# Reordered sums, loads and casts, and filling products in the routing stage of a graph and expert kernel

### Which function is being tuned?

```python
xn = _layernorm(x)
# graph part
h = sigmoid(xn @ wenc.T + benc)
h2 = h @ conv_weight
agg = segment_sum(h2[src] * edge_weight[:, None], dst, num_segments=N)
gnn = (agg + h @ lin_weight.T) @ wdec.T + bdec
# mixer: Q, K, V = _ln(xn @ W + b); phi = tanh(. @ Wf + bf) + 1
a = _ln(out, ga, ba)
mix = a + (gelu(a @ W1 + b1) @ W2 + b2) + xn
x = x + gnn + mix
# experts
xf = _layernorm(x)
scores = softmax(xf @ router_w + router_b)
G, idx = top_k(scores.T, 256)
toks = xf[idx]
h1 = relu(einsum('ekh,ehf->ekf', toks, w1) + b1)
eo = einsum('ekf,efh->ekh', h1, w2) + b2
y = zeros_like(xf).at[idx.reshape(-1)].add((eo * G[..., None]).reshape(-1, H))
return x + y
```

### What was edited?

Five moves. (1) VectorE makes the low rows of a visit in the visit's own step, behind that step's bias sum and around its norm, no longer at the end of the step before. (2) The first wdec load is issued in step T - 1 ahead of chunk loads, no longer in step T behind them. (3) In the FQ pass the tile loads and casts of pair 1 go ahead of the loads and casts of chunks 0 and 1, and TensorE enters the left loop behind its last group of products of pair 0. (4) The cast and the subtraction of the last weight chunk go behind the gelu of tile 0; TensorE waits for that chunk only before the products that read it. (5) TensorE does filling products, whose result nobody reads, at nine places from the end of the last tile to the first expert. Line numbers of after are those of the diff's right side.

```diff
@@ -555,24 +555,28 @@
                     sp.wait_ge(side_turned, KD + t - 1)
                 sp.dma_start(ho_in[t % 2].bitcast(F32), hout_d[t * P:(t + 1) * P, :]).then_inc(side_loaded[t % 2], 16)
 
+            def load_wdec(q):
+                if q == 0:
+                    sp.wait_ge(edge_step, LEFT_READY)
+                    sp.wait_ge(h_turned, T)
+                else:
+                    sp.wait_ge(side_turned, q)
+                sp.dma_start(wd_in, wdec[q * P:(q + 1) * P, :]).then_inc(side_loaded[q % 2], 16)
+
             def load_row(to, v):
                 sp.dma_start(to, v.partition_broadcast(P)).then_inc(row_loaded, 16)
 
             for n in range(NS):
                 load_raw(n + 2)
+                if n == T - 1:
+                    load_wdec(0)
                 for c in range(KD, KD * NP):
                     if slot_of_load(c) == n:
                         load_chunk(c)
                 if n % T == 1 and n // T + 1 < NP - 1:
                     load_bias(n // T + 1)
-                if T <= n < T + KD:
-                    q = n - T
-                    if q == 0:
-                        sp.wait_ge(edge_step, LEFT_READY)
-                        sp.wait_ge(h_turned, T)
-                    else:
-                        sp.wait_ge(side_turned, q)
-                    sp.dma_start(wd_in, wdec[q * P:(q + 1) * P, :]).then_inc(side_loaded[q % 2], 16)
+                if T < n < T + KD:
+                    load_wdec(n - T)
                 if n >= V0:
                     t = n - V0
                     if t == 0:
@@ -594,10 +598,13 @@
                 if i > 1:
                     load_hout(3 * i - 4)
                 load_raw(NS + 2 * i + 2)
-                if i < 2:
-                    for c in (2 * i, 2 * i + 1):
+                if i == 1:
+                    for c in (2, 3):
                         load_chunk(KD * NP + c)
                 load_raw(NS + 2 * i + 3)
+                if i == 0:
+                    for c in (0, 1):
+                        load_chunk(KD * NP + c)
                 if i == 0:
                     sp.wait_ge(acc_read, NS)
                     sp.dma_start(beta_v, betav.partition_broadcast(P)).then_inc(gv_loaded, 16)
@@ -1097,8 +1104,8 @@
                                   iota_f[:, :].unsqueeze(1).to_broadcast([P, S, P]),
                                   rel.unsqueeze(2).to_broadcast([P, S, P]), ALU.is_equal).then_inc(vis_oh, 1)
 
-            def rows_low(v):
-                for k in range(S):
+            def rows_low(v, ks):
+                for k in ks:
                     c = S * v + k
                     dve.wait_ge(row_hi, c + 1)
                     dve.scalar_tensor_tensor(rows_at(v, k), rows_at(v, k).bitcast(F32), w_t[:, c:c + 1],
@@ -1304,8 +1311,13 @@
                         softmax_part(1)
                     if n == V0 + 1:
                         softmax_part(4)
+                    ahead = 2 if kind_of(q) in NORMS else S
+                    if visit_at(n) is not None:
+                        rows_low(visit_at(n), range(ahead))
                     if kind_of(q) in NORMS:
                         step_norm(q)
+                    if visit_at(n) is not None:
+                        rows_low(visit_at(n), range(ahead, S))
                 if visit_at(n + 1) is not None:
                     visit_onehot(visit_at(n + 1))
                 for c in range(KD, KD * NP):
@@ -1323,8 +1335,6 @@
                     left_table()
                 if n == T + 1:
                     finish_qprobe()
-                if visit_at(n + 1) is not None:
-                    rows_low(visit_at(n + 1))
             def plus_ones(i, half):
                 dve.wait_ge(tanh_done, T + KD * i + 4 * half + 4)
                 if by_k(i):
@@ -1447,6 +1457,8 @@
                 unless_first(dve, t, s4_ready, t)
                 dve.tensor_tensor(z1, mB[:, 0:MLP], b1_row, ALU.add).then_inc(z1_ready, 1)
                 def gelu_low():
+                    if isinstance(t, int) and t == 0:
+                        tail_low(NCH - 1)
                     dve.wait_ge(g_hi, t + 1)
                     dve.tensor_tensor(hlo_all[:, :], mB[:, :], hh_all[:, :].bitcast(F32), ALU.subtract).then_inc(g_lo, 1)
 
@@ -1496,7 +1508,7 @@
                 for half in range(2):
                     plus_ones(i, half)
                 if i == NQ - 1:
-                    for c in (9, 10, 11):
+                    for c in (9, 10):
                         tail_low(KD * NP + c)
 
             for i in range(NQ):
@@ -1990,6 +2002,8 @@
             def fin_step(t, u):
                 act.wait_ge(z1_ready, t + 1)
                 act.activation(z1, z1, ACT.Gelu).then_inc(gelu_ready, 1)
+                if isinstance(t, int) and t == 0:
+                    tail_high(NCH - 1)
                 act.wait_ge(s4_ready, t + 1)
                 unless_first(act, t, fin_ready, t)
                 act.copy(hh_all[:, :], mB[:, :]).then_inc(g_hi, 1)
@@ -2010,10 +2024,10 @@
                 unless_first(act, t, s7_ready, t)
                 act.copy(xfT, tp[:, :]).then_inc(xfT_ready, 1)
 
+            for h in range(2):
+                pair_high(1, h)
             tail_high(C0)
             tail_high(C0 + 1)
-            for h in range(2):
-                pair_high(1, h)
             for n in range(KD):
                 pair_tanh(0, n)
             pair_store(0)
@@ -2446,13 +2460,15 @@
                 if not is_last(t, T):
                     turn_gelu()
                 if isinstance(t, int) and t == 0:
-                    pe.wait_ge(w_split, UH + NCH)
+                    pe.wait_ge(w_split, UH + NCH - 1)
                 pe.wait_ge(ho_split, t + 1)
                 unless_first(pe, t, x2_ready, t)
                 for h in range(2):
                     if h == 1 and is_last(t, T):
                         turn_gelu()
                     for k in range(KE):
+                        if isinstance(t, int) and t == 0 and (h, k) == (0, KE - 1):
+                            pe.wait_ge(w_split, UH + NCH)
                         xk = slice(k * P, (k + 1) * P)
                         wk = slice(k * D + h * D // 2, k * D + (h + 1) * D // 2)
                         to = acc[1][:, h * D // 2:(h + 1) * D // 2]
@@ -2505,7 +2521,7 @@
                 if i == 0:
                     if n == 3:
                         kv_step(T - 1)
-                    if n == 6:
+                    if n == KD - 1:
                         left_visits()
                 elif i < NQ - 1:
                     if n in (0, 3, 6) and (i, n) != (1, 0):
@@ -2551,13 +2567,21 @@
                         last.then_inc(fq_sum, 1)
                     between(i, n)
 
+            def keep_clock(n):
+                for m in range(n):
+                    pe.matmul(acc[0][:, 0:P], ident[:, :], ones[:, :], start=True, stop=True)
+
             for i in range(NQ):
                 fq_pair(i)
             pe.wait_ge(w_split, UH + KD * NP + KE)
             pe.wait_ge(side_copied, KD + T)
             final_turns(pe, fin_step)
+            pe.wait_ge(o_ready, T)
+            keep_clock(18)
             turn_xf(T - 1)
+            keep_clock(4)
             route_logits(T - 1)
+            keep_clock(9)
 
 
             pe.wait_ge(rt_dve, RT_WIDE)
@@ -2569,8 +2593,10 @@
             pe.wait_ge(g_lo, T)
             pe.wait_ge(tri_ready, 3)
             for b in range(NB):
+                keep_clock(8)
                 pe.wait_ge(rt_dve, RT_REACHED[b])
                 pe.matmul(mB[:, 0:1], blk, reached[:, b:b + 1], start=True, stop=True).then_inc(rt_pe, 1)
+            keep_clock(3)
             pe.wait_ge(rt_dve, RT_LIMIT)
             pe.transpose(mA[:, 256:256 + P], lim_row, ident[:, :]).then_inc(rt_pe, 1)
             pe.wait_ge(rt_dve, RT_MARKS)
@@ -2624,10 +2650,13 @@
                         last = pe.matmul(to, relu_lo[:, xk], hi, start=False, stop=k == FMLP - 1)
                 last.then_inc(down_done, 1)
 
+            keep_clock(5)
             for e in range(2):
                 lists(e)
+            keep_clock(8)
             for h in range(2):
                 turn_tokens(0, h)
+            keep_clock(8)
             for e in range(NX):
                 pe.wait_ge(tok_lo, 2 * e + 2)
                 pe.wait_ge(mw_lo, 8 * e + 4)
```

### Where does the old version spend its time?

One profiled execution on the slowest core, in us unless ns is written; L12 is line 12 of the kernel. 1 busy time (PEld: TensorE's weight loads), 2 busy tenths in 40 slices (PEclk: granted clock), 3 DMA queues, 4 the chain that ended last, 5 costly groups with the idle time before them and its releaser, 6 DMA issues. The chain is left out here.

```text
span 1404.3 us, 19528 instructions
## 1 busy us (share of the span) xinstructions
PE 1305.5 (93%) x7151; PEld 1129.6 (80%) x7151; DVE 835.6 (60%) x1784; ACT 597.5 (43%) x909; POOL 445.7 (32%) x344
## 2 busy tenths in 40 slices
PE   5999999999999999999999799899999837999996
PEld 4788777777888888888888799788888637999985
DVE  5774488765676535465535223676777466667572
ACT  3333356564655545554323222423232212555562
POOL 1000256653655556666523212021121101121211
PEclk9999999999999999999999899999999956999998
DMA  7443567676777766676835464432422115788883
GB/s 213 164 161 134 173 187 204 187 195 221 227 228 204 230 184 184 181 237 195 226 111 181 148 212 156 142 126 76 134 84 99 63 54 210 215 249 270 233 265 59
DMA packets 85007, 246.45 MB, mean 175 GB/s; under 512 B 16715, under 2 KB 31402, under 8 KB 84924
## 3 DMA queue, kind: packets, MB, share of 16 engines
q1 hardware_dynamic: 46588, 138.31, 29.6%
q0 software_dynamic: 20912, 69.79, 20.7%
q10 hardware_dynamic: 17424, 37.25, 7.3%
HBM read 181.38 MB, written 63.93 MB: 175 GB/s over the span
## 5 line engine op out<-in xcount | busy, mean ns | idle before, releaser
L2354 PE MATMUL acc<-W,xh_all 128*128 128x512 f32 x640 | 255.9, 400 | 0.0
L2355 PE MATMUL acc<-W,xh_all 128*128 128x512 f32 x640 | 251.0, 392 | 0.0
L770 POOL DMA_INDIRECT W<-h_d,edge_cols x170 | 167.6, 986 | 185.9 <-PE mB L2254 142.6
L2357 PE MATMUL acc<-W,xl_all 128*128 128x512 f32 x640 | 198.6, 392 | 0.0
L1104 DVE SCALAR_TENSOR_TENSOR W<-W,edge_cols 128x500 fp32r<-128x500 f32 x170 | 114.2, 736 | 119.9 <-ACT W L1854 119.7
L1854 ACT ACTIVATE W<-W,edge_cols 128x500 fp32r<-128x500 f32 x170 | 106.6, 703 | 136.4 <-PE mB L2254 132.9
L759 POOL TENSOR_TENSOR xl_all<-raw,xh_all 128x1024 fp32r<-128x1024 f32 x40 | 96.1, 2403 | 207.0 <-ACT xh_all L1790 206.4
L2357 PEld LDWEIGHTS acc<-W,xl_all 128*128 128x128 f32 x640 | 120.9, 189 | 26.0
L2354 PEld LDWEIGHTS acc<-W,xh_all 128*128 128x128 f32 x640 | 120.9, 189 | 24.4 <-issue 0.5
L2355 PEld LDWEIGHTS acc<-W,xh_all 128*128 128x128 f32 x640 | 121.2, 189 | 23.7
L2608 PE MATMUL acc<-xh_all,W 128*128 128x256 f32 x256 | 75.7, 296 | 2.4 <-DVE xl_all L1629 2.4
(11 more groups left out here) (431 smaller groups left out, 3322.9 us busy)
## 6 DMA issues: line engine op xcount, KB each, us to landing
wraw<-in_L_ffn_w_dram SPq DMA_DIRECT2D x32, 512.0 KB
raw<-xT_d SPq DMA_DIRECT2D x30, 512.0 KB, 4.7
za<-in_L_ffn_w_dram SPq DMA_DIRECT2D x16, 512.0 KB
zn<-in_L_ffn_w_dram SPq DMA_DIRECT2D x16, 512.0 KB
xT_d<-ot ACTq DMA_DIRECT2D x10, 512.0 KB, 2.6
qT_d<-ot ACTq DMA_DIRECT2D x10, 512.0 KB, 5.5
kT_d<-ot ACTq DMA_DIRECT2D x10, 512.0 KB, 4.2
raw<-kT_d SPq DMA_DIRECT2D x10, 512.0 KB, 4.5
```

The source lines that it names most:

```text
L770: nc.gpsimd.indirect_dma_start(rows_at(v, k).bitcast(F32), None, h2_d[:, :], bass.IndirectOffsetOnAxis(ap=src_t[:, c:c + 1].bitcast(U32), ...
L2354: pe.matmul(to, xh[u][:, xk], slot_hi(s, 512 * h, 512 * h + 512), start=k == 0, stop=False)
L2355: pe.matmul(to, xh[u][:, xk], slot_lo(s, 512 * h, 512 * h + 512), start=False, stop=False)
L2357: last = pe.matmul(to, xl[u][:, xk], slot_hi(s, 512 * h, 512 * h + 512), start=False, stop=k == KD - 1)
```

### How fast was the old version?

| what | value |
|---|---|
| median of 3 runs | 1404.8 us (1403.34 to 1405.14) |
| profiled execution, its own time | 1405.98 us |
| its span in the profile | 1404.3 us |
| TensorE busy | 1305.5 us (93%) |
| VectorE busy | 835.6 us (60%) |
| ScalarE busy | 597.5 us (43%) |
| GpSimd busy | 445.7 us (32%) |
| mean granted TensorE clock | 0.958 of full speed |

### What was predicted before the run?

TensorE, busy 93% of the span, was taken to set the time, so waits removed come off the end: 6 + 5.9 + 7.5 + 2.5 + 6 = 27.9 us, less a fifth 22.5, giving 1382.0 us, range 1372.0 to 1393.0.

### Faster or slower?

The edit saved 1.8% of the run time.

| | before | after |
|---|---|---|
| median, runs of one comparison | 1404.97 us (1403.34 to 1405.76) | 1379.45 us (1377.74 to 1379.86) |
| span of the profiled execution | 1404.3 us | 1378.2 us |
| mean granted clock | 0.958 | 0.987 |
| TensorE busy | 93% | 96% |

The kernel became faster: the ratio is 0.9818 (95% interval 0.9804 to 0.9832), 25.5 us. Moves 2, 3 and 5 brought time, as the kernel is slower with each of them undone; move 4, the gelu's, did by the records only, and the low rows, move 1, lost 4.5 us.

What follows compares the result with a forecast made beforehand.

Steps and rivals of the forecast that it cites:

- a fifth for waits behind these ones: Whole kernel: the summed gain of 27.9 us is cut to 22.5 us for waits that come up behind the removed ones.
- Bias sum ahead of the low rows: In the passes: the turning of zn finds the bias sum ready, so 6 of its 6.7 us wait go.
- way to the other side: Rounds, lists, turns, visits: clock stays 0.50 despite fillers, late low rows hold up visits; 1410 us, chance of slower 0.03.
- wdec load sooner: In the passes: the wdec load leaves before two chunk loads, so its whole wait of 5.9 us goes.
- Left loop: Wait for the gathered row, 11.2 us: loop starts 4 to 5 us sooner, about 3 us of products precede; 7.5 off.
- Gelu of tile 0 ahead of the last chunk: Tile 0: the gelu no longer follows the last chunk's cast and subtraction, so 2.5 of 4.1 us go.
- Routing: From routing to the first expert: filling products mostly hold the clock, at 0.50 before; 6 of some 8 us won.

### Why was the prediction right on the sum and wrong on one of its terms?

The forecast was 1382.0 us, the time is 1379.45. The mechanism held in the main in four of the five moves and failed in one. That the sum came so near is in part luck. The failed term missed by 10.5 us and the gelu's by 1.4; the three others were too small by 1.3, 4.3 and 2.6 us, which makes good 8.2 of that. The 3.7 us that are left lie within the 5.4 us that were taken off as a fifth for waits behind these ones (a full fifth of 27.9 would leave 22.3 and not 22.5). The main cause of the gain is that TensorE no longer waits in two places for a single small transfer (the left loop's row, wdec) and no longer works at half clock from the last tile to the first expert. The moves undone one at a time cost 11.8 us (order of the left loop), 7.2 us (wdec load) and 8.6 us (filling products), 27.6 in all; the low rows take 4.5 back and the gelu brings 1.1 by the records, which makes 24.2 of the 25.5 us measured. These differences come from ratios to before and are each good to some 3 us. What is said by the records compares the start of the same product of TensorE in two traces.

- **Bias sum ahead of the low rows, forecast 6 us won: this step failed.** It read the 6.7 us that TensorE waits for zn, the normed tile that it turns, as caused by the bias sum that stands behind the low rows of a visit. With the sum ahead of them the wait is 7.5 us, and with this move alone taken back 7.7. The sum does start sooner: in the step shown below 0.14 us behind TensorE's last product in place of 1.43. Yet zn ends 7.19 us behind that product, and ended 7.10 before. The reason lies in GpSimd. In each visit it issues five gathers and then the subtraction of the tile's low part, 2.4 us long; and a VectorE instruction with two inputs, in the chain to zn, ends only when that subtraction ends, whenever the sum was. In 16 of the 30 norms after, and in 20 of 30 before, it is held so, and each time it ends 0.02 or 0.03 us behind the subtraction. VectorE's timeline, after (the third line is a one-column instruction that takes 0.22 us when nothing holds it):

```profile
285.83 1.22 DVE L1185 SCALAR_TENSOR_TENSOR za<-acc,bias 128x1024 f32<-128x1024 f32 x1 [3.01 <-PE acc L2371]
...
289.35 2.49 DVE L1199 SCALAR_TENSOR_TENSOR lns<-lns 128x1 f32<-128x1 f32 x1
...
292.07 0.81 DVE L1202 TENSOR_SCALAR zn<-za,lns 128x1024 f32<-128x1024 f32 x1
```

  and GpSimd's, in the same step:

```profile
289.39 2.42 POOL L766 TENSOR_TENSOR xl_all<-raw,xh_all 128x1024 fp32r<-128x1024 f32 x1
```

  It runs from 289.39 to 291.81, the one-column instruction to 291.84. In the kernel before the same pair ends at 294.35 and 294.38, and its sum started at 289.76. In two other steps the move made the wait longer, from 0.7 to 1.2 us: there the norm stands behind a low row, and that row, held by the subtraction, takes 3.3 us in place of 0.73.

- **What the move cost, not forecast where it fell.** By the records the kernel after loses 4.7 us in the two steps that hold the softmax parts. The low rows stand behind them there, the softmax parts wait for TensorE (5.6 and 2.8 us), and TensorE's visit then waits for the rows. With the rows put ahead of the softmax parts alone the kernel took 1375.06 us, 5.1 less by the ratios. With the whole move taken back it took 1376.36 us: the move lost 4.5 us, by the ratios and by the records. The prediction had named late low rows only as its way to the other side, spread over all visits and with its clock failing too.

- **wdec load sooner, forecast 5.9 us: right in its mechanism, too small.** Undone alone it cost 7.2 us, 8.6 by the records. On the kernel before, after gains 7.8 us there by the records. The term counted the wait and left out the clock: before, it was at half level for 6.8 us, and 5.3 of these lay behind the wait, where TensorE worked at half speed; that is an estimate of 2.6 us more (half of 5.3). 5.9 and 2.6 make 8.5, less a wait for zn of 0.7 us that is new behind it.

- **Left loop, forecast 7.5 us: right, too small.** Undone alone it cost 11.8 us; TensorE's later place alone, undone, cost 1.0, within the noise. The term left 3.7 of the 11.2 us standing, but the wait is gone: the loop started by more than the 4 to 5 us of the estimate, as its gather left 8.9 us sooner beside what the passes had won. The clock was left out here too: 10.2 us at half level before, about 3.9 of them with work behind the wait. The tile casts ahead of the gather stood behind two chunk casts on ScalarE, and the first of these had waited for a transfer (5.0 us) that the estimate had not counted. Part came back as a new wait of 2.4 us for a tile of the graph's output, with the clock at half level for 3.4 us behind it, so that the records show 9.6 us between before and after.

- **Gelu of tile 0 ahead of the last chunk, forecast 2.5 us: 1.1 by the records.** No run isolates it. The turn of the gelu came 4.0 us sooner, and the wait for it fell from 4.1 to 0.2 us; then TensorE waited 3.1 us for the last chunk itself, since ScalarE waited 3.6 us for its transfer, and the clock stood at half level for 3.4 us behind that wait. The figure is one execution's: in the six kernels of the experiments, which all have this move, the wait for the last chunk is 1.3 to 3.8 us, and the same stretch shows between 0.4 us lost and 2.9 won on before. The wait behind the wait was seen (a fifth taken off the sum) but not priced here.

- **Routing, forecast 6 us: right, too small.** Without the filling products the kernel took 1388.76 us, 8.6 more than after, with the clock at half level for 61.4 us. The clock held, as forecast, up to the token lists; the kernel after has no wait of TensorE over 1.2 us there. (Eight filling products take 2.0 us in the rounds, and not 1.8.) The rounds gave only 1.4 us, since VectorE sets their pace; 3.7 us came from the turns and logits ahead of them, 2.0 from there to the first expert's first product and 2.7 in its up products, all of which stood at half clock before.

- **The way to the other side** (clock stays low in spite of the fillers) did not come: a round takes 2.68 us, 2.88 without fillers. Nor do low rows hold up each visit: TensorE's products wait for one once, 1.5 us.

### What carries over to other kernels?

Price a long wait of TensorE together with the work behind it that runs at half clock: here a wait of 5.9 us was worth 7.8, and one of 6.8 us, put back, cost 8.6. Before moving work on one engine to free a result, ask what else that result's chain waits for, here a GpSimd subtraction that holds VectorE. When work is moved later in an engine's program, look for the one or two steps in which something that waits for another engine stands ahead of it. And to place a gain in a trace, take as mark a record of the engine that sets the time, not one that the change itself moves: by the bias sums the low rows seemed to win 2.2 to 2.5 us in the first steps, by TensorE's products 0.5 to 0.8.

### What did the runs show of the hardware?

VectorE's instructions with two inputs in SBUF stand still here while GpSimd subtracts in SBUF. After, the low rows take 974 ns in the mean, before 736. The two lines of the pages:

```profile
L1111 DVE SCALAR_TENSOR_TENSOR W<-W,edge_cols 128x500 fp32r<-128x500 f32 x170 | 156.6, 974 | 0.0
```

```profile
L1104 DVE SCALAR_TENSOR_TENSOR W<-W,edge_cols 128x500 fp32r<-128x500 f32 x170 | 114.2, 736 | 119.9 <-ACT W L1854 119.7
```

Of 170 rows after, 17 take over 0.8 us, and all 17 lie over a subtraction of GpSimd and end 0.54 or 0.55 us behind its end; before, and with the low rows put back in their old place, none takes that long. Together they are 41 us longer than rows of 0.73 us. In one step of the kernel after, VectorE has

```profile
628.45 3.90 DVE L1111 SCALAR_TENSOR_TENSOR W<-W,edge_cols 128x500 fp32r<-128x500 f32 x2
```

and GpSimd

```profile
629.39 2.40 POOL L766 TENSOR_TENSOR xl_all<-raw,xh_all 128x1024 fp32r<-128x1024 f32 x1
```

The Trainium skill, page "SBUF — State Buffer", section "SBUF: two separate sides", says that VectorE and GpSimd share a pair of ports as an exclusive lock, that a VectorE instruction with two SBUF inputs takes part in it against a GpSimd instruction that reads SBUF, and that the loser blocks for the other's whole instruction. The 17 of 17 agree with the blocking. So do the chain to zn, where the two-input instruction is held and the two ahead of it, with one input each, are not (all 13 of each that lie inside a subtraction after take 0.15 or 0.16 us, as outside), and two rows that end in their 0.73 us while the subtraction under them takes 2.60 and 2.85 us, where the other 38 take 2.37 to 2.43. The page also says that whichever starts first gets the pair. The records do not show who took it first: 15 of the 17 rows begin 0.18 to 0.33 us before the subtraction and still wait for it, and the two that went through begin 0.14 and 0.38 us before it; a record's start need not be the moment at which the port is taken, and GpSimd's spans are rough. No run moved the subtraction away, so that it causes the zn wait rests on the ends that coincide in every trace and was not tried.

The clock was at one of its two levels, 1.00 or 0.50, in every record of every trace. The Trainium skill, page "TensorE: Matmul & The Clock Gate", section "What's actually happening", says that it is half or full and follows how busy TensorE has been; the run without filling products (half for 61.4 us) beside the kernel after (10.2 us in that stage) agrees. It fell behind single waits as well, though not behind each: in the kernel after it is at half level for 3.4 us behind the wait of 2.4 us ahead of tile 0 and for as long behind that of 3.1 us in tile 0, and stays full behind one of 1.8 us for zn.
